# Graph network on one core: sixteen opening attention groups in seven buffers, the first projection among the list stages, and other passes between the streams

## The diff under test

In the first attention round 16 groups are unrolled and cycle through all seven buffers; afterwards the ring has four again. The first layer's projection runs as four of its seven tile groups before the matmuls that find the tiles' ends, and the rest while VectorE makes the picks; its weights come over ScalarE's queue. Planes of the relation counts are made inside the round instead of ahead of it. Sums are read together with the addend that follows; biases and residuals are applied ahead of the rounds; a norm's squares are ScalarE's, in two lots; batch norm sums its columns with matmuls by ones, in four pieces, and the first batch norm's scale, bias and relu are applied in the next projection's copy. Clearing the sums is a bf16 matmul instead of an f32 one. Filler matmuls are put at other places.

```diff
+DEPTH = DEEP + AHEAD
+LEAD = 16
...
+LOTS = (0, 13), (13, TILES)
+EIGHTS = (0, 8), (8, 16), (16, 24), (24, TILES)
...
-            if r.layer == 0 and isinstance(i, int) and i < AHEAD:
-                return extra[:, b]
+            if r.layer == 0 and isinstance(i, int) and i < LEAD:
+                n = i % DEPTH
+                return extra[:, n] if n < AHEAD else ring[:, n % DEEP]
             return ring[:, b]
...
-        def blocks(eng, body, before=None):
-
-            for b in range(DEEP):
-                body(b, b, 0, True)
-            with eng.Fori(1, BLOCKS - 1) as j:
-                with (before(j) if before else ExitStack()):
+        def blocks(eng, r, body, before=None):
+
+            lead = lead_of(r)
+            for i in range(lead * DEEP):
+                body(i, i % DEEP, i // DEEP, True)
...
+
+            def squares(n):
+                for k, (t0, t1) in enumerate(LOTS):
+                    act.wait_ge(centred, 2 * n + k + 1)
+                    act.activation(w2[:, t0:t1, :], w1[:, t0:t1, :], ACT.Square).then_inc(squared, 1)
...
                     act.activation(now, now, ACT.Exp).then_inc(r.shares.sem, 1)
-                    staged_already = r.layer == 0 and isinstance(i, int) and i < AHEAD
-                    if not (staged_already or isinstance(i, int) and i >= ITERS - DEEP):
+                    if r.layer == 0 and isinstance(i, int) and i < LEAD - DEEP:
+                        nxt = i + DEPTH
+                        if nxt < LEAD:
+                            r.weighed.wait(act, i + 1)
+                            r.gathered[nxt % DEEP].wait(act, 16 * RUN * (nxt // DEEP))
+                            stage_run(r, nxt, nxt % DEEP)
+                    elif not (isinstance(i, int) and i >= ITERS - DEEP):
                         r.weighed.wait(act, i + 1)
                         stage_run(r, i + DEEP, b)
...
+                    project(pj, bias_column[:, 2:3], scale_column[:, 0:1])
+                else:
+                    project(pj)
+                for k, (t0, t1) in enumerate(EIGHTS):
+                    act.wait_ge(bn_centred, 4 * l + k + 1)
+                    act.activation(w2[:, t0:t1, :], w1[:, t0:t1, :], ACT.Square).then_inc(bn_squared, 1)
                 sqrt(4 + l, st[:, 3, :])
...
             def clear_sums():
                 for b in range(BANKS):
-                    pe.matmul(ps[:, b, :], zero[:], zero[:].unsqueeze(1).broadcast_to([1, 4, P]), start=True, stop=False, skip_group_check=True)
+                    pe.matmul(ps[:, b, :], ident_h[0:1, :], nothing[0:1, 0:1].broadcast_to([1, 512]), start=True, stop=False, skip_group_check=True)
...
             pe.wait_ge(ones_ready, 1)
+            inputs = gats[0][0]
+            inputs.inp.wait(pe, 1)
+            turn_inputs(inputs, 0)
+            for g in range(4):
+                turn_inputs(inputs, g + 1)
+                multiply_inputs(inputs, g)
             for t in range(TILES - 1):
                 pe.wait_ge(below_ready, t + 1)
...
             ins.then_inc(ends_summed, 1)
             pe.wait_ge(passed_ready, 1)
             pe.matmul(ps[:, 3, 0:STEPS], ones[0:TILES - 1, :], tmp_s[0:TILES - 1, :], start=True, stop=True)\
...
+            for g in range(4, len(GROUPS)):
+                if g + 1 < len(GROUPS):
+                    turn_inputs(inputs, g + 1)
+                multiply_inputs(inputs, g)
+            inputs.out.wait(pe, len(GROUPS))
             pe.wait_ge(picks_ready, 1)
...
+                        add_nothing(8)
                         add(i - 1, (b - 1) % 2, 0)
                         look(i * 2, 0)
...
+                    if isinstance(i, int) and i == ITERS - 2:
+                        add_nothing(12)
...
                 if r.layer < 2:
-                    keep_busy(40)
+                    r.ends_back.wait(pe, 16)
+                    keep_busy(30)
...
                         keep_busy(16)
+                    if half == HV - 1:
+                        keep_busy(3)
...
             add_gathered(wgin, gin)
             for l, pj in enumerate(bns):
+                def add_columns(of, k):
+                    t0, t1 = EIGHTS[k]
+                    ins = pe.matmul(ps[:, 3, 0:(t1 - t0) * D], ones[:], of[:, t0:t1, :].rearrange("p t f -> p (t f)"),
+                                    start=k == 0, stop=k == 3, skip_group_check=True)
+                    if k == 3:
+                        ins.then_inc(bn_total, 1)
+
+                def also(g):
+                    if g and g % 2 == 0:
+                        pj.out.wait(pe, g)
+                        add_columns(w1, g // 2 - 1)
+                if l:
...
-                for n in range(2):
-                    pe.wait_ge(bn_part, 2 * l + n + 1)
-                    pe.matmul(ps[:, 6, 256 + n * D:256 + (n + 1) * D], ones[:], st[:, 2 * n, :], start=True, stop=True)\
-                      .then_inc(bn_total, 1)
+                project(3 + l, pj, w1 if l else y, D, also)
+                pe.wait_ge(bn_part, l + 1)
+                add_columns(w1, 3)
+                for k in range(4):
+                    pe.wait_ge(bn_squared, 4 * l + k + 1)
+                    add_columns(w2, k)
 
...
                 then(v.tensor_tensor(st[0:D, 0:2, :], att[:, l], wn[:, l:l + 1, 0:D].broadcast_to([D, 2, D]), ALU.mult))
                 then(v.tensor_reduce(wn[:, l, D:], st[0:D, 0:2, :].rearrange("p a (h c) -> p (a h) c", c=C), X, ALU.add))
+            attention_weights(0)
...
+
+            def relation_planes():
+
                 then(v.tensor_reduce(inv_degree[:], u[:, :, 0:REL], X, ALU.add))
+                done(v.tensor_scalar(lone[:], inv_degree[:], 0.5, None, ALU.is_lt))
                 then(v.tensor_scalar(inv_degree[:], inv_degree[:], 1.0, None, ALU.max))
                 then(v.reciprocal(inv_degree[:], inv_degree[:]))
...
 
+                    if r.layer == 0 and isinstance(i, int) and i == DEEP:
+                        relation_planes()
...
-                then(v.tensor_tensor(sm[0], ex, exs, ALU.add))
-                then(v.tensor_scalar(sm[1], sm[0], 0.5, None, ALU.is_lt))
-                then(v.tensor_tensor(sm[2], exs, sm[1], ALU.add))
-                then(v.tensor_tensor(sm[3], ex, sm[2], ALU.add))
-                then(v.tensor_scalar(sm[3], sm[3], 1e-16, None, ALU.add))
+                then(v.tensor_tensor(sm[2], exs, lone[:].unsqueeze(2).broadcast_to([P, TILES, HEADS]), ALU.add))
+                then(v.scalar_tensor_tensor(sm[3], ex, 1e-16, sm[2], ALU.add, ALU.add))
                 done(v.reciprocal(sm[4], sm[3]))
...
-            def read_sums(r, dst, n):
+            def read_sums(r, dst, onto):
                 r.summed.wait(v, HV)
                 for b in range(BANKS):
-                    m, ts = of_bank(flat, b, 0, n)
-                    done(v.tensor_copy(dst[:, ts, 0:n], m))
+                    m, ts = of_bank(flat, b, 0, D)
+                    done(v.tensor_tensor(dst[:, ts, :], m, onto[:, ts, :], ALU.add))
...
-                if r.layer == 0:
-                    counted_round(r)
-                else:
-                    sum_round(r, count)
                 ex_.vec.wait(v, 16 * 2)
                 bias = lambda k: rel_bias[:, r.layer, k, :].unsqueeze(1).broadcast_to(wide)
-                then(v.tensor_tensor(w1, u[:, :, 0:D], rr[:, :, 0:D], ALU.add))
-                done(v.tensor_tensor(w2, rr[:, :, D:2 * D], bias(1), ALU.add))
-                then(v.tensor_tensor(w1, w1, bias(0), ALU.add))
-                then(v.tensor_scalar(w2, w2, 0.0, None, ALU.max))
-                then(v.scalar_tensor_tensor(y[:], w1, 0.0, w2, ALU.max, ALU.add))
+                root, rest = rr[:, :, 0:D], rr[:, :, D:2 * D]
+                ex_.out_v.wait(v, 6 * TILES)
+                done(v.tensor_tensor(root, root, bias(0), ALU.add))
+                then(v.tensor_tensor(rest, rest, bias(1), ALU.add))
+                if r.layer == 0:
+                    then(v.tensor_scalar(rest, rest, 0.0, None, ALU.max))
+                    counted_round(r)
+                    then(v.scalar_tensor_tensor(y[:], w1, 0.0, rest, ALU.max, ALU.add))
+                else:
+                    then(v.scalar_tensor_tensor(rest, rest, 0.0, x[:], ALU.max, ALU.add))
+                    sum_round(r, count)
+                    then(v.scalar_tensor_tensor(w1, w1, 0.0, rest, ALU.max, ALU.add))
                 v.sem_inc(r.finished.sem, 1)
-            then(v.tensor_tensor(w1, x[:], y[:], ALU.add))
...
-            mixed_round(gin, None)
             then(v.tensor_scalar(small[:, 0, 0:1], eps1[:, 0:1], 1.0, None, ALU.add))
-            then(v.scalar_tensor_tensor(w2, x[:], small[:, 0, 0:1], u[:, :, 0:D], ALU.mult, ALU.add))
-            then(v.tensor_tensor(w1, x[:], w2, ALU.add))
+            mixed_round(gin, None, own_share)
+            read_sums(gin, w1, y[:])
...
             mixed_round(wgin, weight)
-            then(v.tensor_tensor(y[:], u[:, :, 0:D], x[:], ALU.add))
+            read_sums(wgin, y, x)
...
```

(105 more changed lines are left out.)

51 lines of the change are left out of this document (31 added, 20 removed).

## The computation

```python
x = layernorm(x + gat(x))         # three attention layers, 8 heads, self loops; relu between them
x = layernorm(x + rgcn(x))        # two relation layers
x = layernorm(x + gin(x))
x = layernorm(x + wgin(x))

def gat_layer(x):                 # h = (x @ W).reshape(N, 8, 8)
    e = leaky_relu(alpha_s[src] + alpha_d[dst], 0.2)
    ex = exp(e - segment_max(e, dst)[dst])
    alpha = ex / (segment_sum(ex, dst)[dst] + 1e-16)
    return segment_sum(h[src] * alpha, dst) + b
def rgcn_layer(h):                # 65 relations; mean over the edges of a node and a relation
    conv = relu(einsum('nrd,rdk->nk', mean, W_r) + h @ root + bias)
    return conv + relu(h @ res_W + res_b)
def gin(x):  return (1 + eps) * x + segment_sum(x[src], dst)
def wgin(x):
    y = segment_sum(x[src] * edge_weight, dst) + x
    y = relu(bn(y @ W1 + b1, gamma1, beta1))     # bn: mean and variance over the nodes
    return relu(bn(y @ W2 + b2, gamma2, beta2))
```

## The kernel as it stood

| what | number |
|---|---|
| median of 3 runs | 4254.1 us (4253.97 to 4257.18) |
| profiled execution | 4246.99 us, span 4245.2 us |
| GpSimd busy in indirect DMAs of attention (L636) | 1148.9 us, 957 ns each |
| GpSimd busy in those of relation and sum rounds (L654) | 745.6 + 660.8 us |
| chain that ended last | POOL 55%, issue 19%, PE 16%, DVE 7% |
| granted TensorE clock, whole span | 0.592 |
| first attention gather begins | 55.26 us |
| projection of the first layer | 27.99 to 46.5 us |
| picks of the lists (L976) | 46.56 us, 13.28 us long |
| one step of the adds in an attention round's last but one group, at 1219 us | 0.72 us (two matmuls and two more) |
| the same in the last group, at 1229 us | 0.38 us |
| column reduction of a batch norm (L1837) | 2.83 us |

### Profiler output for the unedited kernel

The page is one execution under the profiler, slowest core; times in us unless marked ns, Lnnn a source line. Parts: engine busy times, 40 slices in busy tenths (PEclk is TensorE's granted clock), DMA queues, the critical chain, the costliest instruction groups (busy, mean ns, idle before and its releaser), DMA issues.

```text
span 4245.2 us, 55468 instructions
## 1 busy us (share of the span) xinstructions
PE 2601.8 (61%) x15413; PEld 2236.8 (53%) x15414; DVE 2121.4 (50%) x4726; ACT 359.3 (8%) x994; POOL 2643.9 (62%) x2751
## 2 busy tenths in 40 slices
PE   7687675666675666649544458733334666556664
PEld 5587663666664666624444444333333666456553
DVE  7644343343443343455555566422227666397745
ACT  1000000000000000025000004300000000000000
POOL 4767764777736777720677760277774777577771
PEclk7555555555555555569555558755555777667766
DMA  1222212222202222319421216511111111011110
GB/s 54 57 58 59 56 39 59 55 56 54 61 24 70 55 55 55 72 64 385 133 53 51 53 35 272 228 26 26 26 26 29 32 30 28 25 33 31 28 26 12
DMA packets 175145, 275.21 MB, mean 65 GB/s; under 512 B 88497, under 2 KB 91017, under 8 KB 162533
## 3 DMA queue, kind: packets, MB, share of 16 engines
q1 hardware_dynamic: 86281, 177.57, 12.0%
q0 software_dynamic: 87552, 94.95, 10.8%
q10 hardware_dynamic: 1200, 1.20, 0.2%
HBM read 161.45 MB, written 110.86 MB: 64 GB/s over the span
## 4 chain that ended last, share of the span: by engine, by line
POOL 55%; issue 19%; PE 16%; DVE 7%; DMA 2%; ACT 0%; POOLq 0%; SPq 0%; DVEq 0%; ACTq 0%
POOL ring L654 31%; POOL ring L636 23%; PE ps L1220 6%; PE ps L1078 3%; PE ps L1140 2%; PE ps L926 1%; PE ps L1080 1%; PE ps L1005 1%; PE ps L916 1%; DVE onehot L1469 0%; DMA ring<-x_table,idx_now 0%; PE ps L1049 0%; DMA gat_nodes<-ends_table 0%; PE ps L976 0%; PE ps L940 0%
## 5 line engine op out<-in xcount | busy, mean ns | idle before, releaser
L636 POOL DMA_INDIRECT ring<-gat_table,idx_now x1200 | 1148.9, 957 | 466.1 <-issue 365.6
L1140 PE MATMUL ps<-ring,onehot 128*128 x3328 | 667.6, 384 | 939.8 <-DMA ring<-rel_table,idx_now 462.9
L1140 PEld LDWEIGHTS ps<-ring,onehot 128*128 128x128 f32 x3328 | 633.1, 292 | 981.1 <-issue 980.7
L654 POOL DMA_INDIRECT ring<-rel_table,idx_now x782 | 745.6, 954 | 602.5 <-ACT idx_now L846 365.1
L1078 PE MATMUL ps<-arena 128*128 128x80 f32 x2496 | 844.1, 442 | 64.5 <-issue 61.5
L654 POOL DMA_INDIRECT ring<-x_table,idx_now x694 | 660.8, 952 | 286.2 <-issue 209.0
L1078 PEld LDWEIGHTS ps<-arena 128*128 128x128 f32 x2496 | 669.0, 327 | 76.6 <-issue 76.3
L1080 PEld LDWEIGHTS ps<-pick_ends,arena 128*88 128x88 f32 x2496 | 508.0, 263 | 0.0
L1080 PE MATMUL ps<-pick_ends,arena 128*88 (+1 forms) x2496 | 461.5, 255 | 0.0
L1463 DVE TENSOR_SCALAR onehot<-iota,node_of,count 128x128 f32<-128x128 f32 x832 | 225.0, 375 | 398.2 <-PE ps L1140 390.4
L1731 DVE TENSOR_SCALAR arena<-ps,tile_code 128x512 bf16<-128x512 f32 x550 | 367.1, 737 | 0.3 <-DVE gat_nodes L1761 0.2
(11 more groups left out here) (310 smaller groups left out, 2450.0 us busy)
## 6 DMA issues: line engine op xcount, KB each, us to landing
arena<-node_rows SPq DMA_DIRECT2D x208, 256.0 KB, 3.2
rel_table<-arena SPq DMA_DIRECT2D x48, 1056.0 KB, 4.0
rel_table<-arena SPq DMA_DIRECT2D x48, 1024.0 KB, 3.9
ring<-gat_table,idx_now POOLq DMA_INDIRECT x1200, 2.4
ring<-rel_table,idx_now POOLq DMA_INDIRECT x782, 2.4
ring<-x_table,idx_now POOLq DMA_INDIRECT x694, 2.4
arena<-in_L_gnn_W SPq DMA_DIRECT2D x4, 1040.0 KB, 8.5
gat_nodes<-ends_table SPq DMA_DIRECT2D x3, 1000.0 KB, 4.7
```

Of the source, the lines that this page charges most:

```text
L636: pool.indirect_dma_start(out=rows_at(r, i, b)[:, k, :], out_offset=None, in_=gat_table, in_offset=bass.IndirectOffsetOnAxis(ap=idx_now[:, ...
L654: pool.indirect_dma_start(out=rows[:, b * HALF + k, :], out_offset=None, in_=table, in_offset=bass.IndirectOffsetOnAxis(ap=idx_now[:, b, k ...
L1140: ins = pe.matmul(flat[:, bass.ds(to[k], D)], onehot[:, q, k, :], rows_flat[:, bass.ds(row[k], D)], start=False, stop=False, skip_group_ch ...
```

## Forecast, written ahead of the run

The prediction took GpSimd's gathers to bound the kernel in the opening attention round, with one engine at a time between streams; terms summed to 91 us, 4254 - 91 = 4163, said as 4166 for hidden gains, range 4138 to 4196.

## On the chip

Change in run time: -1.8%.

The changed kernel took 4176.85 us (median of 4 runs, 4175.4 to 4178.87) where the one before took 4254.03 us (4 runs, 4251.88 to 4257.18): ratio 0.9817, 95% interval 0.9801 to 0.9832, or 77 us less. The forecast was 4166 us, 4138 to 4196.

The account below looks back on a forecast made before the run.

Parts of the forecast that it names:

- GpSimd stands 22 us because no buffer is free; seven buffers remove it: Opening attention round, 200 to 240 us: sixteen groups in seven buffers remove GpSimd's stand; with the earlier gathers about 28 us.
- Gathers begin 6 us sooner: Opening: projecting before and among the lists moves work ahead of the picks, gathers begin about 6 us sooner.
- The projections between attention layers run on the higher clock, 7 us in each of two seams, and three small operations fall away: Attention seams: transposes at 0.63 instead of 0.99 us save about 7 us per seam; three fewer small operations, 1 us each time.
- Fillers lower the adds near the end of a round from 0.72 to 0.38 us a step, 3 us in each of three rounds: Last group of each attention round: adds at 0.38 instead of 0.72 us a step on a raised clock, 3 us three times.
- Relation rounds lose nine passes, 17 us; the sum rounds three, 6 us: Other seams: relation rounds lose four and five wide passes after the sum, 17 us; the next two rounds three, 6 us.
- Four norms gain 0.8 us each: Other seams: four norms gain 0.8 us each, 3 us.
- The batch norms gain 11 us: Two batch norms: reductions of 2.83 us and squares traded for pipelined pieces, four passes between and behind them lost, 11 us.
- More unrolled groups stall on instructions, and fillers overrun: 4264 us: Opposite case: twelve more unrolled groups stall 5 us each, filler matmuls end after their data, 4264 us; slower given 0.015.

## Afterwards

### Why the prediction held, and which of its terms missed

The kernel became 77 us faster, 4254 to 4177 us; 4166 us was forecast, 4138 to 4196. The largest cause, 25.5 of the 69 us by which the traces differ, is that GpSimd's gathers of the first attention round are one unbroken stream that starts sooner. The next are seams: 16.5 us behind the relation rounds and 14.9 us between the attention layers. The forecast added up 91 us and took off 3 for what might hide. Two of its terms, 9 and 11 us, came out near nothing, another was undersized by 4 us, and the time is inside the range because the range is wide enough for that.

- **GpSimd stands 22 us because no buffer is free; seven buffers remove it.** Right, with a smaller share of its own. Before, one gather waited 21.36 us for ScalarE's copy of the indices; after, none did. With the old buffers alone put back the wait was 14.35 us, the first ends table came 15.8 us later, and the kernel took 4199.1 us. The other 7 us of the stand would have gone without the buffers, by the round's earlier start: with the old buffers the first exponential still came at 170.9 us instead of 183.1. No run took away the whole of that start; the earlier projection is 5.3 us of it, and what the rest is made of stays open.
- **Gathers begin 6 us sooner.** Right in mechanism, a little high: 49.77 us instead of 55.26, and 49.9 to 52.0 us in five other kernels with the same early projection. With the projection alone put back behind the tiles' ends the first gather came at 54.87 us and the ends table 4.7 us later. Both together were put at 28 us and gave 25.5.
- **The projections between attention layers run on the higher clock, 7 us in each of two seams, and three small operations fall away.** Right: the seams take 25.2 and 25.3 us instead of 32.7 and 32.6, four transposes take 0.63 us instead of 0.99, and the granted clock is 0.96 instead of 0.50. With the fillers alone put back to where they ended 5.7 us ahead of the projection, the seams took 31.7 us each and the kernel 4193.3 us; the 1 us that is still missing to 32.7 is the small operations. By the Trainium skill, page "TensorE: Matmul & The Clock Gate", section "What's actually happening", the throttled state is the default and activity releases it; the trace agrees here (0.50 and 0.96 for the same matmuls), though in other stretches the clock fell with TensorE busy, as told below.
- **Fillers lower the adds near the end of a round from 0.72 to 0.38 us a step, 3 us in each of three rounds.** This step failed. In the second round eight steps did go to 0.38 us and took 2.7 us less, nearly what was forecast, but the price was put at nothing: the eight fillers ahead of them took 3.4 us, where TensorE would have had adds to do after 0.5 us, and the steps behind were at 0.72 us again. Twelve more fillers only filled a wait there. From the last gather to the return of the ends table the three rounds took 107.2 us before and 106.5 us after: 0.7 us in place of 9. Over six traces with these fillers it was 101.9 to 108.3 us, so never 9 us less. Fillers pay where TensorE would wait for something else.
- **Relation rounds lose nine passes, 17 us; the sum rounds three, 6 us.** Right in mechanism, a little high: one pass of each relation round, a plain maximum, had taken 1.0 us and not 1.8. The seams behind the relation rounds are 6.5 and, without the norm's 1.7, 8.3 us shorter; those of the sum rounds 3.9 and 2.0. With the passes put back behind the sums the first three of these seams took 18.6 us more, and the kernel 4209.2 us; 9.3 us more came at its end, most of it from a lower clock in a projection.
- **Four norms gain 0.8 us each.** Undersized: each takes 8.7 us instead of 10.4, that is 1.7 us, 7 us in all instead of 3. ScalarE's squares of one half ran beside VectorE's work on the other, while the square pass of 1.82 us disappeared from VectorE.
- **The batch norms gain 11 us.** This step failed: from the end of the residual add to the last norm they take 59.3 us where they took 59.6. The passes did fall away, and each mean was made in 2.0 us less. But the column sums put inside the projections, two of 1.1 us in each, and in the second the copies that now apply scale and bias (0.77 us instead of 0.58) made these 1.8 and 2.1 us longer; the sums of the squares are four f32 matmuls of 4.7 us and 5.8 us; and the 16 fillers that had run beside three VectorE passes now kept the second projection waiting, 6.2 us from the reciprocal to its first transpose, where it had been 5.7 us with the passes. With eight fillers put ahead of the wait that was 1.1 us, but the projection itself took 3.1 us longer on a lower clock, so 2.0 us were gained there; the kernel took 4168.2 us, most of that difference outside this stretch. The forecast counted passes that leave VectorE and not what replaces them on TensorE.
- **More unrolled groups stall on instructions, and fillers overrun: 4264 us.** The first half did not happen: in the windows of the unrolled groups GpSimd worked 15.1 of 20 us as in the old steady state. The second half did, in the batch norms and near the ends of the attention rounds, at a size of a few us. Twelve groups at 5 us would have been 60 us; what made up the rest of this sum was not worked out.

### What to carry to other kernels

Find where the engine that sets the pace stands still, and what it waits for, before making anything faster: 21 us lay in one wait of GpSimd, and deeper buffers for a part of the loop took it away. When passes are moved off a seam, look at everything that had been placed in their shadow: filler matmuls that cost nothing under three VectorE passes stood 4.8 us on the chain without them. Place fillers by the event that precedes the work they serve, so that they end when it begins, and count their own time as a term of the sum: here fillers in a wait cost nothing, and fillers ahead of work that was ready cost their length, which the higher clock did not pay back. And compare the edited stretch, not only the whole: two kernels here differed by 8.6 us in their medians and by 2.9 us in what was edited.

### What the runs showed of the hardware that was not expected

- The clock can fall while TensorE works. In the kernel with the passes put back it was 0.50 from 4134 to 4150 us with TensorE busy for 15.91 of 16 us; the matmuls were all f32, and the row of eight took 1.97 us instead of 1.10. The changed kernel had 1.00 in the same projection. The same befell the f32 adds of the last group of an attention round: in the kernel without the fillers near the round's end the clock went from 0.92 to 0.50 in the middle of it, with TensorE busy for 4.10 of 4.10 us behind the fall. It shows in 6 of the 24 attention rounds of the eight traces, where these adds took 8.3 us instead of about 6. In these six rounds, and in no other, the twelve fillers ahead of the adds took 5.04 us. Why the clock falls stays open.
- How soon the clock rises, and how long it stays up, differs between kernels that have the same code there. From the last gather to the return of the ends table the second attention round took 36.3 us in the changed kernel, 33.7 us in the one that differs from it in the batch norm alone, and 37.2 us with the fillers of the seam behind it put back. The twelve fillers ahead of the last adds took 3.8, 4.2 and 4.8 us in the three rounds of the changed kernel. The Trainium skill, page "TensorE: Matmul & The Clock Gate", section "What's actually happening", calls the number of slow matmuls ahead of the rise "run-variable"; the trace agrees with it in these 3.8 to 4.8 us.
- A gather occupies GpSimd for 0.94 us and lands 2.4 us after its issue. The Trainium skill, page "Perfetto Trace Analysis", section "DMA Instruction — SWDGE (GPSIMD)", says that such a slice ends with the writing of the descriptors and not with the data; the trace agrees, and the round's pace goes by the 0.94 us and the 0.30 us between issues.
